# One-part token numbers, summed choices in the ranks, and a reordered end of the attention stage

## What was changed

The token number of a row is carried as one fp16 number in place of two bf16 parts, for the rows of the tokens and for the rows that fill a slot. The choices of tiles 0 to 5 are added up once by VectorE (`chosen_sum`), and the counts of tiles 6 and 7 and the total use the sum. For tiles 6 and 7 the residual plus the gated `acc` is made before the last product is there, and the gated product is added to it in one operation, in place of two. On TensorE `rank(0)` is issued before `logits(2)`, in place of before `logits(3)`; on VectorE `choose(0)` and `first_places()` move ahead, and `slot_token` is made before `slot_f` and `slot_expert`.

```diff
@@ -114,6 +114,7 @@
         v0_raw = shared[:, KT * T:KT * T + KT * D].rearrange("p (k d) -> p k d", k=KT)
         v0_w = cq[:, 1, 0, :].rearrange("p (n k d) -> p n k d", n=2, k=KT)
         gate = sb("gate", [P, 4])
+        chosen_sum = sb("chosen_sum", [P, route.gate_w.shape[2]], BF16)
 
         early_at, early_pick, early_row, early_slot = early_tiles(early, NT, route.gate_w.shape[2])
 
@@ -147,10 +148,10 @@
         pt_done, pthi_done, ptlo_done = sem("pt_done"), sem("pthi_done"), sem("ptlo_done")
         pv_done, o_read, clip_done, grid_done, cq_done = (
             sem("pv_done"), sem("o_read"), sem("clip_done"), sem("grid_done"), sem("cq_done"))
-        tile_out, counted = sem("tile_out"), sem("counted")
+        tile_out, counted, chosen_summed = sem("tile_out"), sem("counted"), sem("chosen_summed")
         place_chain, early_placed, tops_found = sem("place_chain"), sem("early_placed"), sem("tops_found")
         out_done, acc_read = sem("out_done"), sem("acc_read")
-        gated, x_reloaded, x1_ready = sem("gated"), sem("x_reloaded"), sem("x1_ready")
+        gated, x_reloaded, x1_ready, x1_begun = sem("gated"), sem("x_reloaded"), sem("x1_ready"), sem("x1_begun")
         x1_stats, x1_mean, x1_eps, x1_rstd_ready = sem("x1_stats"), sem("x1_mean"), sem("x1_eps"), sem("x1_rstd_ready")
         xnt_turned, xnt_ready, logits_done, capped = sem("xnt_turned"), sem("xnt_ready"), sem("logits_done"), sem("capped")
         choice_chain, chosen_ready = sem("choice_chain"), sem("chosen_ready")
@@ -582,12 +583,21 @@
                     pe.wait_ge(aff_done, 3 * U)
                 if part == 1:
                     pe.wait_ge(place_chain, 1)
+                if part == 2:
+                    pe.wait_ge(chosen_summed, 1)
                 for t in RANKED[part]:
                     to = route.bank[:, (NT + t) * E:(NT + t + 1) * E]
-                    for earlier in range(t):
-                        pe.matmul(to, route.ones[:], route.chosen[:, earlier, :], start=earlier == 0, stop=False)
+                    for i, v in enumerate(chosen_ahead(t)):
+                        pe.matmul(to, route.ones[:], v, start=i == 0, stop=False)
                     m = pe.matmul(to, route.before[:], route.chosen[:, t, :], start=t == 0, stop=True)
                 m.then_inc(counted, 1)
+
+            def chosen_ahead(t):
+
+                first = RANKED[2][0]
+                if t < first:
+                    return [route.chosen[:, i, :] for i in range(t)]
+                return [chosen_sum[:]] + [route.chosen[:, i, :] for i in range(first, t)]
 
             steps(step)
             scores(29, 1, 0, 0)
@@ -647,17 +657,16 @@
             out_project(G - 1, 1, 3, 31, 0, s_bank[0][:, 0:H])
             out_project(G - 1, 1, 3, 31, 1, s_bank[1][:, 0:H])
             turn_hat(2)
+            rank(0)
             logits(2)
             turn_hat(3)
             turn_hat(4)
-            rank(0)
             logits(3)
             logits(4)
             rank(1)
             rank(2)
-            for t in range(NT):
-                pe.matmul(route.bank[:, 2 * NT * E:(2 * NT + 1) * E], route.ones[:], route.chosen[:, t, :],
-                          start=t == 0, stop=False)
+            for i, v in enumerate(chosen_ahead(NT)):
+                pe.matmul(route.bank[:, 2 * NT * E:(2 * NT + 1) * E], route.ones[:], v, start=i == 0, stop=False)
             pe.matmul(route.bank[:, 2 * NT * E:(2 * NT + 1) * E], route.ones[:], route.bias[:],
                       start=False, stop=True).then_inc(route.ranked, 1)
 
@@ -1017,20 +1026,35 @@
                 else:
                     dve.tensor_tensor(a, acc_bank[:], a, ALU.add).then_inc(acc_read, 1)
 
-            def accumulate_last(st):
-                dve.wait_ge(tile_out, st + 1)
-                a = acc[:, NT - ST + st, :]
-                dve.tensor_tensor(a, s_bank[st][:, 0:H], a, ALU.add).then_inc(acc_read, 1)
-
-            def x1_tiles(n):
-
-                tiles = HATS[n]
+            def x1_begin():
+
                 dve.wait_ge(x_reloaded, 16)
                 dve.wait_ge(gated, 3)
-                dve.wait_ge(acc_read, U - B + n + 1)
-                for t in tiles:
+                dve.wait_ge(acc_read, U - B)
+                for t in range(NT - ST, NT):
                     dve.scalar_tensor_tensor(x1[:, t, :], acc[:, t, :], attn_gate[:, 0:1], x1[:, t, :],
-                                             ALU.mult, ALU.add).then_inc(x1_ready, 1)
+                                             ALU.mult, ALU.add).then_inc(x1_begun, 1)
+
+            def x1_sum(st):
+
+                dve.wait_ge(tile_out, st + 1)
+                dve.wait_ge(x1_begun, st + 1)
+                t = NT - ST + st
+                dve.scalar_tensor_tensor(x1[:, t, :], s_bank[st][:, 0:H], attn_gate[:, 0:1], x1[:, t, :],
+                                         ALU.mult, ALU.add).then_inc(x1_ready, 1)
+
+            def x1_tiles(n):
+
+                tiles = HATS[n]
+                if n < B - 1:
+                    dve.wait_ge(x_reloaded, 16)
+                    dve.wait_ge(gated, 3)
+                    dve.wait_ge(acc_read, U - B + n + 1)
+                    for t in tiles:
+                        dve.scalar_tensor_tensor(x1[:, t, :], acc[:, t, :], attn_gate[:, 0:1], x1[:, t, :],
+                                                 ALU.mult, ALU.add).then_inc(x1_ready, 1)
+                else:
+                    x1_sum(n - B + 1)
                 for t in tiles:
                     dve.wait_ge(x1_ready, t + 1)
                     dve.bn_stats(x1_stat6[:, t, :], x1[:, t, :]).then_inc(x1_stats, 1)
@@ -1390,17 +1414,19 @@
             x1_tiles(2)
             quantise(31, 1)
             x1_normalise(2)
+            x1_begin()
             find_top(0)
-            accumulate_last(0)
+            choose(0)
             x1_tiles(3)
-            accumulate_last(1)
             x1_tiles(4)
             x1_normalise(3)
-            choose(0)
             x1_normalise(4)
+            first_places()
             find_top(1)
             choose(1)
-            first_places()
+            dve.wait_ge(chosen_ready, 2)
+            with nc.allow_low_precision(reason="sums of up to six zeros and ones are exact"):
+                dve.tensor_reduce(chosen_sum[:], route.chosen[:, 0:NT - ST].rearrange("p t e -> p e t"), AX, ALU.add).then_inc(chosen_summed, 1)
             find_top(2)
             choose(2)
             dve.tensor_tensor(route.gap[:, :, 0:E], route.cap[:], over_e(route.top[:, :, 0], NT), ALU.subtract)
@@ -1662,12 +1688,12 @@
         row_place = sb("row_place", [P, TOP * NT])
         at_place, _, early_row, _ = early_tiles(early, NT, E)
         at_slot = sb("at_slot", [P, TOP * NT, SLOTS], BF16)
-        id_slot = sb("id_slot", [P, 2, TOP * NT, SLOTS], BF16)
+        id_slot = sb("id_slot", [P, TOP * NT, SLOTS], F16)
         slot_token = sb("slot_token", [P, SLOTS], mybir.dt.uint32)
         factor = sb("factor", [P, TOP, NT])
         left = sb("left", [P, 2, TOP * NT])
         factor_part = sb("factor_part", [P, 3, TOP * NT], BF16)
-        off_place = sb("off_place", [P, TOP * NT])
+        row_id = sb("row_id", [P, TOP * NT])
         scale_slot = sb("scale_slot", [P, 3, TOP * NT, SLOTS], BF16)
         row_scale = sb("row_scale", [P, SLOTS])
         silu_first = sb("silu_first", [P, 1])
@@ -1677,9 +1703,9 @@
         in_last = sb("in_last", [P, E], BF16)
         over = sb("over", [P, E])
         fill_place = sb("fill_place", [P, E])
-        fill_off = sb("fill_off", [P, E])
+        fill_row = sb("fill_row", [P, E])
         fill_at_slot = sb("fill_at_slot", [P, E, SLOTS], BF16)
-        fill_id = sb("fill_id", [P, 2, E, SLOTS], BF16)
+        fill_id = sb("fill_id", [P, E, SLOTS], F16)
         fill_at_place = sb("fill_at_place", [P, E, P], BF16)
         row_out = sb("row_out", [P, SLOTS])
         wrap = sb("wrap", [P, SLOTS])
@@ -1787,9 +1813,8 @@
             for i, (j, t) in enumerate(order):
                 if i == len(order) // 2:
                     pe.wait_ge(placed, 1)
-                for part in range(2):
-                    m = pe.matmul(y_bank[1][:, 0:SLOTS], at_place[:, j, t, :], id_slot[:, part, j * NT + t, :],
-                                  start=i == 0 and part == 0, stop=i == len(order) - 1 and part == 1)
+                m = pe.matmul(y_bank[1][:, 0:SLOTS], at_place[:, j, t, :], id_slot[:, j * NT + t, :],
+                              start=i == 0, stop=i == len(order) - 1)
             m.then_inc(tokens_found, 1)
 
             def find_scales():
@@ -1810,9 +1835,8 @@
 
                 pe.wait_ge(fill_known, 1)
                 for t in range(E):
-                    for part in range(2):
-                        m = pe.matmul(y_bank[1][:, SLOTS:2 * SLOTS], fill_at_place[:, t, :], fill_id[:, part, t, :],
-                                      start=t == 0 and part == 0, stop=t == E - 1 and part == 1)
```

(45 more changed lines are left out.)

## What the kernel has to compute

```python
# x is (4, 256, 256) fp32: 1024 tokens, 8 tiles of 128
x = x + tanh(g_xattn) * attention(layernorm(x), ctx)        # fp8-rounded projections, 16 heads
xh = layernorm(x)
logits = 30 * tanh(xh @ w_gate / 30)                        # 8 experts
probs = softmax(logits)
_, idx = top_k(probs, 2)
weights = probs * one_hot(idx).sum(-2)
out = 0
for e in range(8):
    out = out + (silu(xh @ w1[e]) * (xh @ w3[e])) @ w2[e] * weights[:, e:e+1]
x = x + tanh(g_ffn) * out
```

## Where the time went without the edit

| | before |
|---|---|
| three runs, us | 699.54, 699.77, 703.19 |
| median, us | 699.77 |
| span of the profiled execution, us | 698.4 |
| TensorE busy, share of the span | 92% |
| VectorE / ScalarE / GpSimd busy | 86% / 79% / 67% |
| mean granted TensorE clock | 0.967 of full speed |

### One profiled run, no edit

How to read it: one execution, slowest core, us unless ns; L and a number is a source line. 1 busy time by engine, 2 the same in 40 slices (tenths; PEclk the granted TensorE clock), 3 DMA queues, 4 the chain that set the end, 5 groups by cost and what they waited for, 6 DMA issues and landing times. The chain is left out here.

```text
span 698.4 us, 14919 instructions
## 1 busy us (share of the span) xinstructions
PE 640.8 (92%) x4548; PEld 586.4 (84%) x4549; DVE 600.3 (86%) x1387; ACT 550.0 (79%) x1927; POOL 464.4 (67%) x646
## 2 busy tenths in 40 slices
PE   1579999999999999999999999999998569999994
PEld 0578899999999999999999999999977457888883
DVE  7787899999989999998999999888898777777772
ACT  5787889988998999899899989988874145566671
POOL 4777777688677768867776886787664425554542
PEclk9969999999999999999999999999999569999998
DMA  7101101021020101102000110100098402333232
GB/s 224 61 1 52 41 1 31 2 61 32 1 61 2 31 1 62 31 1 61 1 32 1 54 44 1 61 1 1 1 376 317 159 30 47 53 53 52 46 42 26
DMA packets 35509, 37.72 MB, mean 54 GB/s; under 512 B 2704, under 2 KB 30352, under 8 KB 35440
## 3 DMA queue, kind: packets, MB, share of 16 engines
q1 hardware_dynamic: 31024, 30.84, 13.3%
q0 software_dynamic: 4416, 6.03, 5.4%
HBM read 31.62 MB, written 5.24 MB: 53 GB/s over the span
## 5 line engine op out<-in xcount | busy, mean ns | idle before, releaser
L1433 POOL TENSOR_SCALAR shared<-shared,rsum 128x256 f32<-128x256 f32 x256 | 143.5, 572 | 55.6 <-DVE rsum L995 50.6
L698 ACT ACTIVATE shared<-s,nmax 128x256 f32<-128x256 f32 x256 | 122.2, 498 | 23.2 <-DVE nmax L990 23.1
L1427 POOL TENSOR_TENSOR rstd<-rstd,half 128x7 f32<-128x7 f32 (+1 forms) x64 | 87.9, 1374 | 5.3
L990 DVE TENSOR_REDUCE nmax<-s 128x2 f32<-128x512 f32 x128 | 86.5, 678 | 2.8 <-PE s L379 2.6
L1000 DVE TENSOR_TENSOR pt_lo<-t,pt_hi 128x512 fp32r<-128x512 f32 x124 | 84.1, 678 | 1.9 <-ACT pt_hi L706 0.9
L706 ACT CAST pt_hi<-t 128x512 fp32r<-128x512 f32 x124 | 74.0, 597 | 9.8 <-PE t L394 7.3
L714 ACT ACTIVATE shared<-route_bank,head_w 128x512 f32<-128x512 f32 (+1 forms) x124 | 81.5, 689 | 0.0
L394 PE MATMUL t<-ident,shared 128*128 128x128 f32 x496 | 75.8, 276 | 5.8 <-POOL shared L1433 2.5
L985 DVE TENSOR_TENSOR qk_lo<-shared,qk_hi 128x512 fp32r<-128x512 f32 x96 | 78.2, 814 | 2.5 <-POOL qk_hi L1444 1.4
L335 PE MATMUL pj_a<-w_ring,xq 128*128 128x256 f32 x488 | 72.7, 292 | 6.8 <-POOL xq L1509 6.8
L1984 DVE TENSOR_TENSOR w_lo<-expert_w,w_hi 128x1024 fp32r<-128x1024 f32 x46 | 56.3, 1225 | 25.8 <-ACT w_hi L1861 25.1
(11 more groups left out here) (271 smaller groups left out, 1933.4 us busy)
## 6 DMA issues: line engine op xcount, KB each, us to landing
expert_w<-in_w SPq DMA_DIRECT2D x24, 512.0 KB, 8.9
spare<-in_wT SPq DMA_DIRECT2D x19, 256.0 KB, 3.0
wp_raw<-in_wpT SPq DMA_DIRECT2D x16, 256.0 KB, 3.0
spare<-in_wkvT SPq DMA_DIRECT2D x16, 128.0 KB, 3.2
spare<-in_wT SPq DMA_DIRECT2D x9, 128.0 KB, 3.4
spare<-in_x SPq DMA_DIRECT2D x1, 1024.0 KB, 5.9
x_hat<-acc SPq DMA_DIRECT2D x1, 1024.0 KB, 4.7
out<-spare SPq DMA_DIRECT2D x1, 1024.0 KB, 6.9
```

The costliest lines, as they stand in the source:

```text
L698: e = act.activation(probs[:, st, h * S:(h + 1) * S], s_bank[st][:, h * S:(h + 1) * S], ACT.Exp, bias=nmax[:, st, h:h + 1], accum_out=psum ...
L990: dve.tensor_reduce(nmax[:, st, :], s_bank[st][:].rearrange("p (h t) -> p h t", h=2), AX, ALU.max, negate=True).then_inc(max_done, 1)
L1427: pool.tensor_tensor(rstd[:, st, c], rstd[:, st, c], half[:, c], ALU.pow).then_inc(rstd_ready, 1)
L1433: m = pool.tensor_scalar(probs[:, st, c], probs[:, st, c], rsum[:, st, h:h + 1], 1.0, ALU.mult, ALU.mult)
```

## Timing with the edit

Change in run time: -0.25%.

| | before | changed |
|---|---|---|
| median, us | 700.41 (20 runs, 698.98 to 703.19) | 698.50 (20 runs, 697.10 to 700.10) |
| ratio to before | | 0.9975, 95% interval 0.9967 to 0.9984 |
| profiled execution: time / span, us | not recorded / 698.4 | 698.2 / 696.4 |

A forecast was written before the change was run, and what follows sets the result against it. A serial chain of small operations between the last attention product and the first expert product was taken to set the end. Savings of 1.1 + 0.5 + 0.2 = 1.8 us took 699.8 to 698.0 us, range 696.5 to 699.5.

The forecast's parts named there:

- The addition of the last tile: End of attention: tile 7's addition into acc (0.43 us) goes, so its norm starts about 0.4 us sooner.
- The ranking of the first tiles taken out from in front of the logits: Before the last logits: ranking tiles 0 to 3 moves into an earlier wait, so logits(3) comes 0.3 us sooner.
- Nine rank products in place of 24: Last ranks, 1.12 us before the expert chain: fewer products give back about 0.4 us.
- One operation less for the token numbers: Expert stage, VectorE's chain, last to end before the first expert product: one id_slot operation goes, 0.5 us.
- Half of the fill products: Expert stage, TensorE: half of the fill products go, saving about 0.2 of 0.56 us.
- The gather isn't last: Expert stage: the earlier slot_token helps the gather, which isn't last before the first expert product; no saving counted.
- The slots run on unchanged: Expert slots, after the fill: they run at TensorE's pace, with no change in time.
- The clock back a slot later: TensorE's half clock around the boundary returns a slot later: some 5 us more, about 703.3 us; slower given 0.04.

## Review

### Why the prediction was right, and where its terms were off

The forecast was 1.8 us less, the measured gain 1.75 us (ratio 0.9975, interval 1.1 to 2.3 us). Its frame holds: between the last attention product and the first expert products the end is set by a serial chain of small operations, mostly VectorE's, and an operation taken off that chain brings the end nearer, as far as the next queue lets it. The gain has two sources: the boundary between the stages, where the first operation of the expert stage comes 0.78 us sooner at like clock, and the head of the expert stage, 0.84 us up to the third slot; 0.72 of them is given back later. The largest single piece at the boundary is the residual of the last two tiles: with it alone put back in the changed kernel, that operation came 0.73 us later (13.13 us in place of 12.40). All such times count from one mark, the start of VectorE's last fp16 clip of an attention output, ahead of everything that the change touches. That the sum came so near is in part luck: one term of the forecast was worth nothing, one saving was left out, and the expert slots, forecast unchanged, give back 0.5 us.

- **The addition of the last tile, forecast 0.4 us.** Right in kind, too small. Two additions go, one a tile, and with its wait each held VectorE 0.56 us; the work put ahead of them cost 0.4 us of that by delaying the first sum. With the old residual put back alone the last normalisation moved from 7.24 to 7.96 us. The forecast had counted one addition of 0.43 us. It had also counted the work ahead as free, from a trace in which the last product took 3.69 us and the first addition waited for it until 3.56 us. With the old attention code and the product at the full clock the first addition began at 2.86 us; behind the work ahead, in the changed kernel, the first sum begins at 3.99.
- **The ranking of the first tiles taken out from in front of the logits, forecast 0.3 us.** This step failed. With the old order put back alone the expert stage began at 12.34 us in place of 12.40. In executions whose last product ran at the full clock, the cap of the last logits came 2.70 us behind the last normalisation with the new order and 3.16 with the old. But the choices moved ahead delay that normalisation itself (to 7.23 or 7.24 us, which is where the kernel with the old attention code and the full clock has it; with the old order 6.49), so the cap came at 9.93 us in place of 9.65, and VectorE reaches its last MAX8 with no idle time, behind its own queue. With the old order VectorE does wait 0.69 us for the logits, and GpSimd's one-hot rows end last. The forecast followed one chain and took the engine that waits at its end to be free.
- **Nine rank products in place of 24, forecast 0.4 us.** The products gave 0.40; the reduction that feeds them took 0.18 back from VectorE's queue. Without the sum the way from the last normalisation to the expert stage took 5.38 us in place of 5.16, so the net is 0.22.
- **One operation less for the token numbers, forecast 0.5 us.** From the first operation of the stage to the first expert product it took 12.30 us before, and 11.86 to 11.89 in every kernel with one-part numbers: about 0.43 us.
- **Half of the fill products, forecast 0.2 us.** TensorE reaches its first output product 0.47 us sooner, but then takes 0.27 us longer to the third slot, where it waits for VectorE. Net 0.20. The forecast leaves out that VectorE, too, has one operation less for the fill (0.34 us): from the first expert product to the third slot it took 14.13 us before and 13.71 changed, twice the 0.20. The other kernel with two-part numbers took 14.01, the others with one part 13.53 to 13.82. That the VectorE operation makes the rest is argued from the order of its queue and was not run by itself.
- **The gather isn't last.** Borne out: in the changed kernel the gathered rows were turned and copied by 561.15 us, VectorE's part of the expert weights ended at 561.92.
- **The slots run on unchanged.** This was wrong by 0.5 us. Every kernel with one-part numbers but one took 5.18 us a slot, and the two without took 5.16; the one exception was uneven and slower. Over some 20 slots this is about 0.4 us given back, and from the third slot to the last output product the two traces show 0.54 (109.65 and 110.19 us). Buffers put back to their old places changed nothing; the cause is open.
- **The clock back a slot later, the way to a slower kernel, 5 us more.** It did not come. From the first expert product to the moment when the granted clock was full again it was 6.0 us before and 5.5 changed. In two other executions it was 3.1 and 3.0 us, and the third slot, which waits for VectorE, began only 0.1 to 0.3 us sooner for it (14.01 against 14.13 us with two-part numbers, 13.53 against 13.82 with one part). But the clock shaped the evidence. In the trace before, TensorE fell to 1.2 GHz during the last attention product, which took 3.69 us. With the token numbers alone changed, and so the same attention code, it stayed at 2.4 GHz, took 2.18 us, and the expert stage began 0.73 us sooner. The Trainium skill, "TensorE: Matmul & The Clock Gate", in "What's actually happening" of "Part 1: The HAM clock gate", says that the number of products that one kernel runs at the low clock at its start differs from run to run. No run here compares the start; in mid-kernel, the 3.69 and 2.18 us are a difference of that kind.

So the two traces add up: 1.51 us at the boundary between the stages, 0.42 up to the first expert product and 0.42 to the third slot are 2.35 us; 0.54 is given back in the slots and 0.18 behind them, and 1.63 is left. Of the 1.51, 0.73 is the clock's, and 0.78 (13.18 to 12.40) the change's, where 1.1 was forecast; without the clock's part about 0.9 us is left of the whole, just below the interval of the measured gain. Executions in which the clock falls early, as in the trace before, gain by estimate 0.6 to 0.7 us more at the boundary, because the old kernel's chain began with the product and the new one's begins with VectorE's queue, which ends later than the product unless that is very late: the changed code began the expert stage at 12.40 us with a product of 2.99 us and at 12.40 with one of 2.18, and its last normalisation moved by 0.09 us with a product that ended 5.09 us behind the mark, where the product before ended at 5.16. How often this happens in timed runs wasn't measured.

The token numbers alone show how little can stay of a gain: in their trace the third slot came 1.47 us sooner, of which 0.73 is the clock's, and 0.65 was given back behind it, so some 0.1 us is left. By time alone the end of the attention stage gave 0.9987 (0.9973 to 1.0000) and the token numbers 0.9995 (0.9982 to 1.0009); their product, 0.9982, is within the interval of the whole, and only the marks in the traces tell the parts from each other. The size of the whole is known to about a microsecond: the changed kernel with two unused buffers added, and no instruction changed, measured 0.9988 (0.9976 to 0.9999), 0.8 us.

### What to carry to other kernels

When a wait is taken out of one engine's chain, look up when the engine that consumes the result will be ready: a gain is worth only what the next queue leaves of it. For changes of a few tenths of a microsecond, leave out one part at a time and read the marks in the trace from an event ahead of the change; and before a difference between two traces is put down to the code, compare the duration of an operation that the change doesn't touch.

### What the runs showed of the hardware

- The same 16 products of 256 columns took 2.17 to 2.18, 2.99, 3.44 or 3.69 us by where TensorE's clock stood at 2.4 and where at 1.2 GHz; the old code behind them moved by 0.73 us between 2.18 and 3.69, the changed code by nothing between 2.18 and 2.99 us.
- At the boundary between the stages the first operation started 0.32 us after the last engine was done when that was TensorE (550.11 to 550.43), and 0.36 when it was GpSimd (549.87 to 550.23).
- From the first expert product to the return of the full clock it took 3.0 to 6.2 us in executions of nearly the same code; between kernels with like token numbers, a return 3 us sooner brought the third slot 0.1 to 0.3 us forward.
- The 512-column expert products stood 230 ns apart in the kernels with two-part token numbers and about 232 with one part, with the same instructions in the slots.
